# Tile order, piecewise first tiles, epilogue spacing and SBUF placement in a split-float32 product with residual LayerNorm

**Profiler page.** One profiled execution on the slowest core, in us unless ns is written; L12 is line 12 of the kernel. 1 busy time (PEld: TensorE's weight loads), 2 busy tenths in 40 slices (PEclk: granted clock), 3 DMA queues, 4 the chain that ended last, 5 costly groups with the idle time before them and its releaser, 6 DMA issues.

```text
span 745.1 us, 8081 instructions
## 1 busy us (share of the span) xinstructions
PE 730.1 (98%) x3136; PEld 583.1 (78%) x3136; DVE 643.7 (86%) x579; ACT 512.7 (69%) x309; POOL 45.9 (6%) x20
## 2 busy tenths in 40 slices
PE   6999999999999999999999999999999999999995
PEld 4777778888888888888888888888888888888884
DVE  3888889998897988989898898988979889898985
ACT  5777877676766667676676766767666676766762
POOL 2555410000000000000000000000000000000000
PEclk9999999999999999999999999999999999999999
DMA  8999999999999999999999999999999999999970
GB/s 325 419 416 417 418 420 421 419 381 382 388 350 405 348 405 387 343 411 353 395 364 372 398 343 415 364 385 365 365 413 357 383 367 369 413 349 390 368 294 15
DMA packets 42374, 277.42 MB, mean 372 GB/s; under 512 B 4832, under 2 KB 5216, under 8 KB 9696
## 3 DMA queue, kind: packets, MB, share of 16 engines
q1 hardware_dynamic: 42336, 276.91, 95.6%
HBM read 272.70 MB, written 4.19 MB: 372 GB/s over the span
## 4 chain that ended last, share of the span: by engine, by line
PE 88%; DMA 8%; DVE 2%; ACT 1%; SPq 0%; issue 0%; DVEq 0%; ACTq 0%
PE sums L324 29%; PE sums L319 29%; PE sums L314 29%; DMA raw<-adj_l 8%; DVE a_lo L235 1%; ACT a_hi L189 1%; PE turned L336 1%; SPq L148 0%; DVE o_sb L284 0%; DVE z L241 0%; ACT yT L198 0%; DVE stats L245 0%; DVE stats L250 0%; SPq L140 0%; DVEq L76 0%
## 5 line engine op out<-in xcount | busy, mean ns | idle before, releaser
L235 DVE TENSOR_TENSOR a_lo<-raw,a_hi 128x2048 fp32r<-128x2048 f32 (+1 forms) x259 | 586.3, 2276 | 89.7 <-ACT a_hi L189 88.9
L189 ACT ACTIVATE a_hi<-raw 128x2048 fp32r<-128x2048 f32 (+1 forms) x259 | 491.5, 1898 | 189.2 <-PE sums L324 164.7
L314 PE MATMUL sums<-a_hi,x_hi 128*128 128x512 f32 x1024 | 284.2, 399 | 6.9 <-ACT a_hi L189 6.7
L324 PE MATMUL sums<-a_lo,x_hi 128*128 128x512 f32 x1024 | 281.9, 397 | 0.4 <-DVE a_lo L235 0.2
L319 PE MATMUL sums<-a_hi,x_lo 128*128 128x512 f32 x1024 | 280.9, 396 | 0.0
L314 PEld LDWEIGHTS sums<-a_hi,x_hi 128*128 128x128 f32 x1024 | 191.7, 188 | 54.2 <-issue 5.8
L324 PEld LDWEIGHTS sums<-a_lo,x_hi 128*128 128x128 f32 x1024 | 191.5, 188 | 50.4 <-DVE a_lo L235 4.4
L319 PEld LDWEIGHTS sums<-a_hi,x_lo 128*128 128x128 f32 x1024 | 192.7, 188 | 47.2
L224 POOL TENSOR_TENSOR x_lo<-x_sb,x_hi 128x512 fp32r<-128x512 f32 x16 | 45.7, 2857 | 50.6 <-ACT x_hi L178 50.6
L198 ACT ACTIVATE yT<-sums,w_sb 128x512 f32<-128x512 f32 x16 | 11.0, 686 | 17.9 <-PE sums L324 17.9
L284 DVE TENSOR_SCALAR o_sb<-z,mean,rstd 128x128 f32<-128x128 f32 x64 | 17.8, 341 | 0.0
(11 more groups left out here) (13 smaller groups left out, 19.9 us busy)
## 6 DMA issues: line engine op xcount, KB each, us to landing
raw<-adj_l SPq DMA_DIRECT2D x255, 1024.0 KB, 7.5
x_sb<-x_l SPq DMA_DIRECT2D x16, 256.0 KB, 12.9
out_l<-o_sb SPq DMA_DIRECT2D x15, 256.0 KB, 7.9
raw<-adj_l SPq DMA_DIRECT2D x4, 256.0 KB, 4.6
out_l<-o_sb SPq DMA_DIRECT2D x2, 128.0 KB, 1.7
ident_sb<-ident_l SPq DMA_DIRECT2D x1, 64.0 KB, 7.6
w_sb<-w_l SPq DMA_DIRECT2D x1, 0.5 KB, 6.6
```

The source lines that it names most:

```text
L189: act.activation(a_hi[:, t % HI, chunks], raw[:, t % RAW, chunks], ACT.Copy)\
L235: vec.tensor_tensor(a_lo[:, t % LO, chunks], raw[:, t % RAW, chunks], a_hi[:, t % HI, chunks].bitcast(F32), ALU.subtract).then_inc(lo_made, 1)
L314: pe.matmul(sums[:, bank], x_hi[:, k * CHUNKS + c], a_hi[:, t % HI, c], start=(k == 0 and c == 0), stop=False)
L324: mm = pe.matmul(sums[:, bank], x_hi[:, k * CHUNKS + c], a_lo[:, t % LO, c], start=False, stop=(k == TPG - 1 and c == CHUNKS - 1))
```

**Starting point.**

| what | value |
|---|---|
| median of 3 runs | 746.7 us (746.68 to 746.86) |
| time of the profiled execution | 746.91 us |
| its span on the core | 745.1 us |
| PE (matmuls) busy | 730.1 us, 98% of the span |
| DVE (VectorE) busy | 643.7 us, 86% |
| ACT (ScalarE) busy | 512.7 us, 69% |
| POOL (GpSimd) busy | 45.9 us, 6% |
| read from HBM | 272.70 MB, 372 GB/s over the span with the writes |

**Task.**

```python
hidden = x * W                       # x: 8192 x 128 float32, W: 128
y      = x + adj @ hidden            # adj: 8192 x 8192 float32
out    = (y - mean(y)) / sqrt(var(y) + 1e-5)     # along the 128 features
```

**Change tried.** Every large SBUF tensor is placed on a multiple of 2048 bytes; small ones stay on 32, and `o_sb` and `ident_sb` move. Before, `w_sb` (4 bytes per partition) and `ident_sb` (512 bytes) lay ahead of `raw`, `a_hi` and `a_lo`. Four groups instead of two share the passage over `x`, with six PSUM banks instead of four. Tiles 0, 1 and 2 are loaded, split and multiplied in four pieces of 256 KB each, where only tile 0 was; in these tiles the products with `a_lo` follow each piece and the products with `x_lo` come last. Epilogues start at least twelve tiles apart, where those of the two first groups were sixteen apart. The load of `w` and the identity matrix is issued with tile 8 instead of tile 1.

```diff
@@ -14,16 +14,23 @@
 EPS = 1e-5
 
 
+LINE = 2048
+
+
 RAW = 6
 HI = 3
 LO = 3
 
 XSEMS = 4
 
-BANKS = 4
-
-
-PAIR = 2
+BANKS = 6
+
+
+FIRST = 4
+
+FINE = 3
+
+APART = 12
 
 
 COPY_AFTER = 2
@@ -45,20 +52,22 @@
     TPG = NC // CHUNKS
     GROUPS = TILES // TPG
     BLOCKS = ROWS // P
-    assert F == P and GROUPS * ROWS == NC * P
+    assert F == P and FINE <= min(FIRST, RAW) and GROUPS * ROWS == NC * P
 
     def tile_at(t):
 
-        if t < PAIR * TPG:
-            return t % PAIR, t // PAIR
+        if t < FIRST * TPG:
+            return t % FIRST, t // FIRST
         return t // TPG, t % TPG
 
     def last_tile(g):
-        return PAIR * TPG - PAIR + g if g < PAIR else (g + 1) * TPG - 1
+        return FIRST * (TPG - 1) + g if g < FIRST else (g + 1) * TPG - 1
 
     def epilogue_from(g):
 
-        return last_tile(PAIR - 1) + g * (TPG // PAIR) if g < PAIR else last_tile(g)
+        if g == 0:
+            return last_tile(FIRST - 1)
+        return max(last_tile(g), epilogue_from(g - 1) + APART)
 
     def epilogue_of(t, after):
 
@@ -66,16 +75,17 @@
 
     def steps(t):
 
-        if t == 0:
-            return [(slice(c, c + 1), c + 1) for c in range(CHUNKS)]
-        return [(slice(0, CHUNKS), CHUNKS + t)]
+        if t < FINE:
+            return [(slice(c, c + 1), t * CHUNKS + c + 1) for c in range(CHUNKS)]
+        return [(slice(0, CHUNKS), made(t))]
 
     def made(t):
-        return CHUNKS + t
+
+        return (t + 1) * CHUNKS if t < FINE else FINE * CHUNKS + t - FINE + 1
 
     with ExitStack() as ctx:
-        def sb(name, shape, dt=F32):
-            return ctx.enter_context(nc.sbuf_tensor(name, shape, dt))
+        def sb(name, shape, dt=F32, align=LINE):
+            return ctx.enter_context(nc.sbuf_tensor(name, shape, dt, align_bytes=align))
 
         def sem(name):
             return ctx.enter_context(nc.semaphore(name))
@@ -83,30 +93,30 @@
         x_sb = sb("x_sb", [P, NC, F])
         x_hi = sb("x_hi", [P, NC, F], F32R)
         x_lo = sb("x_lo", [P, NC, F], F32R)
-        w_sb = sb("w_sb", [P, 1])
-        ident_sb = sb("ident_sb", [P, P])
         raw = sb("raw", [P, RAW, CHUNKS, ROWS])
         a_hi = sb("a_hi", [P, HI, CHUNKS, ROWS], F32R)
         a_lo = sb("a_lo", [P, LO, CHUNKS, ROWS], F32R)
         yT = sb("yT", [P, ROWS])
         z = sb("z", [P, BLOCKS, F])
-        stats = sb("stats", [P, BLOCKS, 6])
-        mean = sb("mean", [P, BLOCKS])
-        gap = sb("gap", [P, BLOCKS])
-        within = sb("within", [P, BLOCKS])
-        var = sb("var", [P, BLOCKS])
-        root = sb("root", [P, BLOCKS])
-        rstd0 = sb("rstd0", [P, BLOCKS])
-        newton = sb("newton", [P, BLOCKS])
-        rstd = sb("rstd", [P, BLOCKS])
         o_sb = sb("o_sb", [P, BLOCKS, F])
+        ident_sb = sb("ident_sb", [P, P])
+        w_sb = sb("w_sb", [P, 1], align=32)
+        stats = sb("stats", [P, BLOCKS, 6], align=32)
+        mean = sb("mean", [P, BLOCKS], align=32)
+        gap = sb("gap", [P, BLOCKS], align=32)
+        within = sb("within", [P, BLOCKS], align=32)
+        var = sb("var", [P, BLOCKS], align=32)
+        root = sb("root", [P, BLOCKS], align=32)
+        rstd0 = sb("rstd0", [P, BLOCKS], align=32)
+        newton = sb("newton", [P, BLOCKS], align=32)
+        rstd = sb("rstd", [P, BLOCKS], align=32)
 
         sums = ctx.enter_context(nc.psum_tensor("sums", [P, BANKS, ROWS], F32))
         turned = ctx.enter_context(nc.psum_tensor("turned", [P, BLOCKS, F], F32))
 
         consts_loaded = sem("consts_loaded")
         x_loaded = [sem(f"x_loaded{i}") for i in range(XSEMS)]
-        first_loaded = [sem(f"first_loaded{c}") for c in range(CHUNKS)]
+        first_loaded = [[sem(f"first_loaded{t}_{c}") for c in range(CHUNKS)] for t in range(FINE)]
         tile_loaded = [sem(f"tile_loaded{s}") for s in range(RAW)]
         x_hi_made = sem("x_hi_made")
         x_lo_made = sem("x_lo_made")
@@ -127,7 +137,7 @@
 
         def tile_landed(t):
 
-            return 16 * (t // RAW + (0 if t % RAW == 0 else 1))
+            return 16 * (t // RAW + (0 if t % RAW < FINE else 1))
 
         block = ctx.enter_context(nc.Block())
 
@@ -143,9 +153,9 @@
                 g, k = tile_at(t)
                 if t >= RAW:
                     sp.wait_ge(lo_made, made(t - RAW))
-                if t == 0:
+                if t < FINE:
                     for c in range(CHUNKS):
-                        sp.dma_start(raw[:, 0, c], adj[0, :, c]).then_inc(first_loaded[c], 16)
+                        sp.dma_start(raw[:, t, c], adj[g * TPG + k, :, c]).then_inc(first_loaded[t][c], 16)
                 else:
                     sp.dma_start(raw[:, t % RAW], adj[g * TPG + k]).then_inc(tile_loaded[t % RAW], 16)
 
@@ -158,7 +168,7 @@
                 if g == 0:
                     load_x(k)
                 load(t)
-                if t == 1:
+                if t == 2 * FIRST:
                     sp.dma_start(w_sb[:, :], w).then_inc(consts_loaded, 16)
                     sp.dma_start(ident_sb[:, :], ident).then_inc(consts_loaded, 16)
                 for done in epilogue_of(t, STORE_AFTER):
@@ -182,8 +192,8 @@
                 if t >= HI:
                     act.wait_ge(tile_used, t - HI + 1)
                 for chunks, _ in steps(t):
-                    if t == 0:
-                        act.wait_ge(first_loaded[chunks.start], 16)
+                    if t < FINE:
+                        act.wait_ge(first_loaded[t][chunks.start], 16)
                     else:
                         act.wait_ge(tile_loaded[t % RAW], tile_landed(t))
                     act.activation(a_hi[:, t % HI, chunks], raw[:, t % RAW, chunks], ACT.Copy)\
@@ -308,21 +318,39 @@
                     pe.wait_ge(x_hi_made, k + 1)
                 if k == 0 and g >= BANKS:
                     pe.wait_ge(sums_copied, g - BANKS + 1)
-                for chunks, count in steps(t):
-                    pe.wait_ge(hi_made, count)
+                def high(chunks):
                     for c in range(chunks.start, chunks.stop):
                         pe.matmul(sums[:, bank], x_hi[:, k * CHUNKS + c], a_hi[:, t % HI, c],
                                   start=(k == 0 and c == 0), stop=False)
-                if g == 0:
-                    pe.wait_ge(x_lo_made, k + 1)
-                for c in range(CHUNKS):
-                    pe.matmul(sums[:, bank], x_lo[:, k * CHUNKS + c], a_hi[:, t % HI, c],
-                              start=False, stop=False)
-                for chunks, count in steps(t):
-                    pe.wait_ge(lo_made, count)
+
+                def low(chunks):
                     for c in range(chunks.start, chunks.stop):
                         mm = pe.matmul(sums[:, bank], x_hi[:, k * CHUNKS + c], a_lo[:, t % LO, c],
                                        start=False, stop=(k == TPG - 1 and c == CHUNKS - 1))
+                    return mm
+
+                def rest_of_x():
+                    if g == 0:
+                        pe.wait_ge(x_lo_made, k + 1)
+                    for c in range(CHUNKS):
+                        mm = pe.matmul(sums[:, bank], x_lo[:, k * CHUNKS + c], a_hi[:, t % HI, c],
+                                       start=False, stop=False)
+                    return mm
+
+                if t < FINE:
+
+                    for chunks, count in steps(t):
+                        pe.wait_ge(hi_made, count)
+                        high(chunks)
+                        pe.wait_ge(lo_made, count)
+                        low(chunks)
+                    mm = rest_of_x()
+                else:
+                    pe.wait_ge(hi_made, made(t))
+                    high(slice(0, CHUNKS))
+                    rest_of_x()
+                    pe.wait_ge(lo_made, made(t))
+                    mm = low(slice(0, CHUNKS))
                 mm.then_inc(tile_used, 1)
 
             def turn(g):
```

**Outcome.** Run time went down by 2.8%.

| what | before | after |
|---|---|---|
| median | 746.78 us (4 runs beside those of after) | 725.5 us (725.24 to 725.99, 4 runs) |
| ratio, 95% interval | | 0.9715 [0.9698, 0.9732] |
| span of the profiled execution | 745.1 us | 724.2 us |
| PE busy | 730.1 us | 709.2 us |

The kernel became 2.85% faster, 21.3 us.

A forecast was written before the change was run, and what follows sets the result against it. The prediction took TensorE to bound the kernel at 2.80 us a tile. From 746.7 us it took 2.0 for the creeping loss and 0.5 for the pieces, giving 744.2 us, range 741.0 to 746.3.

The forecast's parts named there:

- The step that failed: TensorE's matmuls late in the run: one tile of twelve takes 2.80 us, 256 tiles 716.8 us; the change acts on the start.
- start addresses: Every matmul: if addresses cause 0.233 us instead of 0.213, up to 60 us could go; one chance in eight, outside the range.
- Tile order and pieces: Start of the run: spreading x loads over four groups gains about 2 us, loading tiles 1 and 2 in pieces about 0.5.
- creeping loss: Before tile 34: x chunks with every second tile make loads slightly slower than TensorE's 2.80 us a tile; about 2 us goes.
- pieces travel slowly: Loads of the first tiles: pieces in 2 KB runs move at 323 GB/s, making 2 MB about 1.5 us later.
- Epilogues: Ends of groups: they keep their length and stay hidden; stalls from twelve-tile spacing were only part of the slower case, 748.5 us.

**Why the prediction missed.**

**Main cause.** The kernel was faster by 21.3 us because TensorE's matmuls came every 0.227 us instead of 0.233, and that came from the new placement in SBUF. With the placement alone the old kernel took 728.09 us, 18.7 less than the 746.77 beside it; with everything but the placement it took 744.94.

**What of the placement.** Not the multiples of 2048 as such. With every large tensor 672 bytes past a multiple of 2048 the kernel took 726.12 us, as fast as on the multiples. With only the weights `x_hi` and `x_lo` 128 bytes off and the rest on multiples it took 744.13, with 2.80 us a tile. So what decides is how the weights and the moving operands `a_hi` and `a_lo` lie to each other: a shift common to all cost nothing, a shift of one against the other cost half of the gain or more. Before, the weights lay at 128 and the moving operands at 672, because `w_sb` (4 bytes, which take up 32) and the 512 bytes of `ident_sb` stood between them. That the conflict is between TensorE's own two reads is supported, not proved, by the kernel before: its last tile, with VectorE and ScalarE idle and no load left, still ran at 0.93 us for four matmuls. Inside TensorE the mechanism stays open, and so does the exact rule. With `a_hi` alone shifted by 32 bytes the matmuls on `a_lo`, on a multiple of 2048 like the weights, were slowed too, at 742.24 us in all. With `a_hi` at 64 bytes and `a_lo` at 512 (736.35 us), four matmuls of `a_hi` took 0.93 us with `x_hi` but 0.91 with `x_lo`, both on multiples of 2048. Neither a price per shifted operand nor the offset of the pair alone explains that. Both were single runs.

The Trainium skill, in "TensorE: Matmul & The Clock Gate", section "Step-by-step: what each phase is for", speaks of two independent read ports, one for the streaming operand and one for the weights, and says that loading the next weights does not take read bandwidth from the running matmul. The trace does not fit that without limits: with the weights' tensors 128 bytes off, a tile took 2.80 us instead of 2.72. Which read delays the other is not shown.

**The step that failed** was the first: that a tile's 2.80 us is a fixed price, so that only the start could give. The prediction saw that a matmul's 0.233 us is more than the 0.213 us that it reckoned for 512 columns at 2.4 GHz, and that start addresses might be the reason, but put it at one chance in eight and left it out of the range. A gap of 0.020 us in each of 3072 matmuls on a TensorE that is busy 98% of the span was the largest sum in the profile, and the diff touched the one thing, addresses, that all of them share. That called for a range that reached it. Of the 0.020 us, 0.0067 came back: 20.5 us, not the 60 that the prediction named as the limit. No run here has a matmul at 0.213 us; the best pace was 0.227.

**Tile order and pieces** were forecast at 2.5 us, 2.0 from spreading the loads of `x` over four groups and 0.5 from the pieces. With everything but the placement changed they gave 1.8 us; at the faster pace, by the difference of 728.09 and 725.5, 2.6 us. The sum was near; the split is not shown. In the old placement 1.1 us were won by tile 6, where the pieces act, but the new tile order also loads two chunks of `x` (0.5 MB) fewer by then, an estimated 1.3 us at the trace's 417 GB/s; no run had the one without the other. Behind tile 6 only the order acts: up to tile 34 the loss fell from 1.6 us to 0.4. So the creeping loss was there and went, as forecast. Its size of 2.0 did not follow from the prediction's own rates: two tiles and a chunk of `x` are 2.36 MB, 5.66 us at 417 GB/s against 5.60 of TensorE, so an estimated 0.9 us over the 32 tiles.

**That pieces travel slowly**, which the prediction charged with 1.5 us, is not borne out. The 325 GB/s from 6 to 8 us is near the 323 of before, but from 10 to 12 us, with pieces still on their way, the kernel after moved 407. What holds the rate down in the first microseconds stays open.

**Epilogues** twelve tiles apart stayed hidden, as forecast: TensorE's waits in the trace after are 6.5 us for the first `a_hi`, 0.9 us for `a_lo` and 0.8 us for the last transposes. The spacing had not been sixteen tiles throughout: in the kernel before, the transposes of the first three groups start at 108.65, 131.48 and 154.30 us, eight tiles apart, and those of later groups sixteen.

**What to carry to other kernels.**

When TensorE bounds a kernel, look at the start-to-start distance of matmuls where nothing waits, and at where the tensors of weights and moving operands begin. Try them all at the same offset from a multiple of 2048, which gave the fast pace here both at 0 and at 672, and look at the distance again; a few small tensors allocated between them were enough to spoil it. A per-instruction price that looks constant is not thereby a floor: a change that touches what all those instructions share, such as addresses, deserves a range that reaches the floor. Test such a term by itself first; here the kernel with the placement alone showed 18.7 of the 21.3 us.

**What the hardware showed that was not expected.**

- How the SBUF addresses of weights and moving operand lie to each other changes the pace of 128x128 by 128x512 float32r matmuls from 0.227 to 0.233 us, with the granted clock at 1.00 in both. In the first tile, where four matmuls take 1.70 us (9.89 to 11.59 before, 11.01 to 12.71 after), the placement makes no difference; the column of the granted clock reads 1.00 there too.
- The slices themselves need not have the same offset from a multiple of 2048. The four slices of weights in a tile lie 512 bytes apart, the four moving slices 2048, so with the tensors on multiples of 2048 three slices of weights are 512, 1024 and 1536 bytes off. All four are fast: in the third tile of the kernel after, each slice's two matmuls, on `a_hi` and `a_lo`, take 0.45 to 0.46 us. The rows are the starts of the four pairs and of what follows:

```profile
15.65 0.39 PE L323 MATMUL sums<-a_hi,x_hi 128*128 128x512 f32 x1
...
16.11 0.39 PE L323 MATMUL sums<-a_hi,x_hi 128*128 128x512 f32 x1
...
16.56 0.39 PE L323 MATMUL sums<-a_hi,x_hi 128*128 128x512 f32 x1
...
17.02 0.39 PE L323 MATMUL sums<-a_hi,x_hi 128*128 128x512 f32 x1
...
17.47 1.07 PE L336 MATMUL sums<-a_hi,x_lo 128*128 128x512 f32 x4
```

- The levels lie between too: a tile took 2.72 us at offset 0, 2.77 with `a_hi` at 64 and `a_lo` at 512, 2.79 with `a_hi` alone at 32, 2.80 with the weights at 128. None reached 12 times the 0.213 us that the prediction reckoned with; what the rest is was not tried.
- The loads have their own dependence on the place of `raw` (or of `x_sb`, which lay on a multiple of 2048 in the same kernels). From 30 to 90 us the five kernels with `raw` on a multiple of 2048 moved 424 to 425 GB/s, the three with it at 672 bytes 417 to 419, the one with everything at 672 among them. The windows are those of that kernel, then of the one with only the weights shifted:

```profile
30.00:90.00 60.00, 59.75 (x263) 48.97 (x262) 51.65 (x23) 45.58 (x28) 17.50 (x6) 1.00 1.02 419
```

```profile
30.00:90.00 60.00, 60.00 (x260) 48.66 (x259) 52.35 (x23) 45.00 (x28) 17.89 (x6) 1.00 1.01 425
```

The matmuls' pace and the loads' rate are separate: the first of these kernels has the fast matmuls and the slow loads, the second the reverse.
